# Bias and aggregate bias enter each output tile by a stacked matmul, and GpSimd's queue issues the row, bias, LoRA and mixing-weight loads

## The edit

The adds on VectorE of the bias (`add_agg`, first line) and of agg_b times the column sums (`add_agg`, loop) are gone, also for the router. In their place each output tile gets one more matmul of 128x128 by up to 438 columns (`bias_product`). Its stationary operand `agg_s` holds four bands of 32 partitions, made once from the aggregate (`aggregate`): the high part, the low part, and a one in one row each of the two bands for the bias. Its moving operand `stack` holds in the same bands the column sums and the bias, as high and low parts, made for each block by ScalarE (`hi_stack`) and VectorE (`lo_stack`). TensorE waits for `stack_done` before it starts the first batch of the next block. GpSimd's queue issues the loads of the mixing weights, the bias, the LoRA pieces and the rows, each behind a count of split weight tiles (`w_split`) or a store; they were issued by SyncE's queue, between the weight loads. LoRA pieces are split at steps 6 to 9 of the second loop, where it was 12 to 15.

```diff
@@ -59,8 +59,8 @@
 
 
-LORA_AFTER, BIAS_AFTER = 28, 33
-RES_AFTER = [30] + [(n + 1) * CHUNKS for n in range(1, LAST)] + [NW - 2]
+LORA_AFTER, BIAS_AFTER = 22, 17
+KERN_AFTER, ROWS_AFTER = 7, [27, 37]
 
 WARM_UP = 8
@@ -109,12 +109,16 @@
         w_raw = sb("w_raw", [P, WRAW, WMAX])
         res = sb("res", [P, 2, BATCH, WMAX])
-        bias_bc = sb("bias_bc", [P, DOUT])
         wsum = sb("wsum", [P, 2, WMAX])
-        wsum_bc = sb("wsum_bc", [P, 2, WMAX])
+        bias_raw = sb("bias_raw", [P, 2, WMAX])
+        stack = sb("stack", [P, 2, WMAX], F32R)
+        agg_s = sb("agg_s", [P, BATCH, CH], F32R)
+        agg_hi = sb("agg_hi", [P, BATCH * CH], F32R)
+        agg_lo = sb("agg_lo", [P, BATCH * CH])
+        pick = sb("pick", [P, 2])
+        att_rep = sb("att_rep", [KERN, BATCH, P])
         kern = sb("kern", [P, KERN, CH])
         mix = sb("mix", [P, BATCH, CH])
-        low = sb("low", [P, BATCH, RT])
         hw = sb("hw", [P, BATCH, ER])
         ident = sb("ident", [P, P])
...
@@ -140,6 +142,7 @@
         x_raw_in = [sem(f"x_raw_in{s}") for s in range(XRAW)]
         w_raw_in = [sem(f"w_raw_in{s}") for s in range(WRAW)]
+        lora_in = [sem(f"lora_in{i}") for i in range(LORA_PIECES)]
         x_hi_done = sem("x_hi_done")
         x_split = sem("x_split")
...
@@ -213,20 +218,13 @@
                 if i >= XRAW:
                     sp.wait_ge(x_split, i - XRAW + 1)
-                src = x_t[i, :, :] if i < CHUNKS else lora_b[:, (i - CHUNKS) * BANK:(i - CHUNKS + 1) * BANK]
-                sp.dma_start(x_item(i)[0], src).then_inc(x_raw_in[i % XRAW], 16)
+                sp.dma_start(x_item(i)[0], x_t[i, :, :]).then_inc(x_raw_in[i % XRAW], 16)
 
             def load_w(g):
                 if g >= WRAW:
                     sp.wait_ge(w_split, g - WRAW + 1)
                     sp.wait_ge(wsum_added, sums_after(g - WRAW))
                 sp.dma_start(w_item(g)[0], w_tiles[g // CHUNKS][g % CHUNKS, :, :]).then_inc(w_raw_in[g % WRAW], 16)
-
-            def load_res(n):
-                if n >= 2:
-                    sp.wait_ge(stored[n % 2], n // 2 * BATCH * 16)
-                sp.dma_start(res[:, n % 2, :, 0:NOUT[n]],
-                             x_rows[:, :, BASE[n]:BASE[n] + NOUT[n]].rearrange("b p n -> p b n")).then_inc(res_in[n % 2], 16)
 
             for g in range(NW):
@@ -237,15 +235,6 @@
                     sp.dma_start(b2_bc[:, :], b2.partition_broadcast(BATCH)).then_inc(small_in, 16)
                     sp.dma_start(bk[:, :], bias_k).then_inc(small_in, 16)
-                    sp.dma_start(brt_bc[:, :], b_router.partition_broadcast(P)).then_inc(small_in, 16)
-                if g == 8:
-                    sp.dma_start(kern[:, :, :], weight).then_inc(kern_in, 16)
-                if LORA_AFTER <= g < LORA_AFTER + LORA_PIECES:
-                    load_x(CHUNKS + g - LORA_AFTER)
-                if g == BIAS_AFTER:
-                    sp.dma_start(bias_bc[:, :], b_base.partition_broadcast(P)).then_inc(bias_in, 16)
-                if g in RES_AFTER:
-                    load_res(RES_AFTER.index(g))
 
             for n in (LAST - 1, LAST):
@@ -264,8 +253,48 @@
                                     base=0, pattern=[[-1, P]], channel_multiplier=1).then_inc(consts, 1)
             nc.gpsimd.memset(ranked[:, :, :, :], 0.0).then_inc(consts, 1)
+            nc.gpsimd.memset(bias_raw[:, 0, :], 0.0).then_inc(bias_zero, 1)
             for e in range(EXP):
                 nc.gpsimd.memset(inv_k[:, e:e + 1], 1.0 / (e + 1)).then_inc(consts, 1)
+
+            def load_bias(n):
+
+                half = slice(P // 2, P)
+                if n >= 2:
+                    pool.wait_ge(stack_done, 2 * (n - 1))
+                if n == 0:
+                    pool.wait_ge(bias_zero, 1)
+                    pool.dma_start(bias_raw[half, 0, ER:RT], b_router.partition_broadcast(P // 2)).then_inc(bias_in[0], 16)
+                pool.dma_start(bias_raw[half, n % 2, LEAD[n]:WIDTH[n]],
+                               b_base[BASE[n]:BASE[n] + NOUT[n]].partition_broadcast(P // 2)).then_inc(bias_in[n % 2], 16)
+
+            def load_lora(i):
+
+                col = i * BANK
+                pool.wait_ge(x_split, CHUNKS + i - XRAW + 1)
+                pool.dma_start(x_item(CHUNKS + i)[0], lora_b[:, col:col + BANK]).then_inc(lora_in[i], 16)
+
+            def load_rows(n):
+
+                if n >= 2:
+                    pool.wait_ge(stored[n % 2], n // 2 * BATCH * 16)
+                pool.dma_start(res[:, n % 2, :, 0:NOUT[n]],
+                               x_rows[:, :, BASE[n]:BASE[n] + NOUT[n]].rearrange("b p n -> p b n")).then_inc(res_in[n % 2], 16)
+
+            pool.wait_ge(w_split, KERN_AFTER)
+            pool.dma_start(kern[:, :, :], weight).then_inc(kern_in, 16)
+            pool.wait_ge(w_split, BIAS_AFTER)
+            for n in range(2):
+                load_bias(n)
+            for i in range(LORA_PIECES):
+                pool.wait_ge(w_split, LORA_AFTER + i)
+                load_lora(i)
+            for n in range(BLOCKS):
+                if n < 2:
+                    pool.wait_ge(w_split, ROWS_AFTER[n])
+                load_rows(n)
+                if n >= 2:
+                    load_bias(n)
 
 
@@ -275,7 +304,10 @@
             def hi_x(i):
                 raw, hi, _ = x_item(i)
-                act.wait_ge(x_raw_in[i % XRAW], (i // XRAW + 1) * 16)
+                if i < CHUNKS:
+                    act.wait_ge(x_raw_in[i % XRAW], (i // XRAW + 1) * 16)
+                else:
+                    act.wait_ge(lora_in[i - CHUNKS], 16)
                 copy(hi, raw).then_inc(x_hi_done, 1)
 
@@ -300,11 +332,15 @@
                 copy(wsum_hi[:, 0:WIDTH[n]], wsum[:, n % 2, 0:WIDTH[n]]).then_inc(wsum_hi_done, 1)
 
-            def copy_wsum(n):
+            def hi_stack(n):
+
+                slot, w, low, high = n % 2, WIDTH[n], slice(0, P // 2), slice(P // 2, P)
+                if n >= 2:
+                    act.wait_ge(out_done, nth(n - 2, BATCH - 1))
+                act.wait_ge(bias_in[slot], (n // 2 + 1 + (slot == 0)) * 16)
+                copy(stack[high, slot, 0:w], bias_raw[high, slot, 0:w]).then_inc(stack_hi, 1)
                 act.wait_ge(wsum_spread, n + 1)
-                if n >= 2:
-                    act.wait_ge(agg_added, nth(n - 2, BATCH - 1))
-                copy(wsum_bc[:, n % 2, 0:WIDTH[n]], ps[:, (n + 1) % 2, 0, 0:WIDTH[n]]).then_inc(wsum_ready, 1)
+                copy(stack[low, slot, 0:w], ps[low, (n + 1) % 2, 0, 0:w]).then_inc(stack_hi, 1)
 
             def store(n, b):
...
@@ -390,10 +426,18 @@
                 minus(wsum_lo[:, 0:w], wsum[:, n % 2, 0:w], wsum_hi[:, 0:w]).then_inc(wsum_split, 1)
 
+            def lo_stack(n):
+
+                slot, w, low, high = n % 2, WIDTH[n], slice(P // 4, P // 2), slice(3 * P // 4, P)
+                dve.wait_ge(stack_hi, 2 * n + 1)
+                minus(stack[high, slot, 0:w], bias_raw[high, slot, 0:w], stack[high, slot, 0:w]).then_inc(stack_done, 1)
+                dve.wait_ge(stack_hi, 2 * n + 2)
+                minus(stack[low, slot, 0:w], ps[low, (n + 1) % 2, 0, 0:w], stack[low, slot, 0:w]).then_inc(stack_done, 1)
+
             def soft_max():
 
                 dve.wait_ge(att_mm, 3)
-                dve.wait_ge(small_in, 48)
+                dve.wait_ge(small_in, 32)
                 nc.vector.tensor_tensor(out=lg[:, :], in0=ps[0:BATCH, 1, 0, 0:KERN], in1=b2_bc[:, :], op=ALU.add)\
                   .then_inc(soft_step, 1)
@@ -418,15 +462,32 @@
                                         in1=ident[0:KERN, 0:KERN].unsqueeze(1).broadcast_to([KERN, BATCH, KERN]),
                                         op=ALU.mult).then_inc(att_dve, 1)
+                nc.vector.tensor_copy(att_rep[:, :, :], att_t[:, :].unsqueeze(2).broadcast_to([KERN, BATCH, P])).then_inc(att_dve, 1)
+                for i in range(2):
+                    nc.vector.tensor_tensor(out=pick[:, i:i + 1], in0=ident[:, 64 * i:64 * i + 1],
+                                            in1=ident[:, 64 * i + 32:64 * i + 33], op=ALU.add).then_inc(agg_step, 1)
+
+            def aggregate():
+
+                rows = ps[:, 1, 1, 0:BATCH * CH]
+                nc.vector.tensor_copy(agg_hi[:, :], rows).then_inc(agg_step, 1)
+                dve.wait_ge(agg_step, 3)
+                minus(agg_lo[:, :], rows, agg_hi[:, :]).then_inc(agg_step, 1)
+                dve.wait_ge(agg_step, 4)
+                nc.vector.tensor_scalar(agg_lo[:, :], agg_lo[:, :], ident[:, 1:2], pick[:, 1:2], ALU.mult, ALU.add).then_inc(agg_step, 1)
+                dve.wait_ge(agg_step, 5)
+                nc.vector.scalar_tensor_tensor(out=agg_s[:, :, :].rearrange("p b o -> p (b o)"), in0=agg_hi[:, :].bitcast(F32),
+                                               scalar=pick[:, 0:1], in1=agg_lo[:, :], op0=ALU.mult, op1=ALU.add)\
+                  .then_inc(agg_ready, 1)
 
             def mix_kernels(k):
 
                 if k == 0:
                     dve.wait_ge(att_mm, 5)
```

(87 more changed lines are left out.)

## The computation

```python
h = gelu(cond @ W0 + b0); h = gelu(h @ W1 + b1)
att = softmax(h @ W2 + b2)                          # (32, 8)
agg_w = einsum('bk,koi->boi', att, weight)          # (32, 128, 128)
agg_b = att @ bias_k                                # (32, 128)
y = einsum('boi,bih->boh', agg_w, x) + agg_b[:, :, None]
base_out = einsum('bsd,od->bso', y, W_base) + b_base
logits   = einsum('bsd,ed->bse', y, W_router) + b_router
weights  = sparsemax(logits)
h = einsum('bsd,edr->bser', y, lora_A)
out = x + base_out + einsum('bser,bse,ero->bso', h, weights, lora_B)
```

## Where the time went without the edit

| | before |
|---|---|
| time, median of 3 runs | 246.71 us (245.41 to 247.62) |
| profiled execution: its own time | 247.26 us |
| profiled execution: span of the slowest core | 245.1 us |
| TensorE matmuls (PE) | 227.0 us busy, 93%, 1125 instructions |
| VectorE (DVE) | 156.9 us busy, 64% |
| ScalarE (ACT) | 75.0 us busy, 31% |
| GpSimd (POOL) | 1.2 us busy |
| bias load (b_base to all partitions) | 1024 KB, 13.2 us to landing |
| row load of 876 KB (x_rows) | 12.4 us to landing |
| LoRA pieces, 4 of 256 KB | 6.7 us to landing |

### One profiled run, no edit

How to read it: one execution, slowest core, us unless ns; L and a number is a source line. 1 busy time by engine, 2 the same in 40 slices (tenths; PEclk the granted TensorE clock), 3 DMA queues, 4 the chain that set the end, 5 groups by cost and what they waited for, 6 DMA issues and landing times.

```text
span 245.1 us, 3105 instructions; the slowest of 8 cores (239.7 to 245.1 us)
## 1 busy us (share of the span) xinstructions
PE 227.0 (93%) x1125; PEld 211.8 (86%) x1125; DVE 156.9 (64%) x315; ACT 75.0 (31%) x140; POOL 1.2 (0%) x15
## 2 busy tenths in 40 slices
PE   6999999999993599999999999999999999999950
PEld 4998998999993599989999999999999999999930
DVE  3599799999935998797754559744555938100120
ACT  4594965352324332402232162013225001000000
POOL 1000000000000000000000000000000000000000
PEclk9999999999998599999999999999999999999995
DMA  6799985468996264448995831566620061101110
GB/s 146 226 338 286 300 235 146 114 143 177 279 280 207 60 143 108 105 141 212 208 172 110 218 109 38 148 145 117 179 70 0 1 115 34 36 9 30 36 35 2
DMA packets 20679, 33.45 MB, mean 136 GB/s; under 512 B 2224, under 2 KB 17848, under 8 KB 20536
## 3 DMA queue, kind: packets, MB, share of 16 engines
q1 hardware_dynamic: 18936, 30.84, 49.7%
q10 hardware_dynamic: 1728, 2.41, 4.0%
HBM read 29.05 MB, written 4.19 MB: 136 GB/s over the span
## 4 chain that ended last, share of the span: by engine, by line
PE 61%; DVE 20%; DMA 11%; ACT 3%; SPq 1%; issue 1%; DVEq 0%
PE ps L571 20%; PE ps L572 20%; PE ps L573 20%; DMA w_raw<-in_w_tiles 8%; DVE wsum L380 5%; DVE w_lo L358 5%; DMA x_raw<-in_x_t 3%; DVE mix L436 3%; DVE x_lo L358 2%; DVE u_lo L358 1%; ACT x_hi L274 1%; ACT w_hi L274 1%; ACT L325 1%; ACT L315 1%; SPq L223 1%
## 5 line engine op out<-in xcount | busy, mean ns | idle before, releaser
L571 PE MATMUL ps<-w_hi,x_hi 128*128 128x436 f32 (+1 forms) x316 | 115.3, 365 | 0.0
L572 PE MATMUL ps<-w_lo,x_hi 128*128 128x436 f32 (+1 forms) x316 | 114.4, 362 | 0.0
L573 PE MATMUL ps<-w_hi,x_lo 128*128 128x436 f32 (+1 forms) x316 | 114.3, 362 | 0.0
L274 ACT ACTIVATE w_hi<-w_raw 128x436 fp32r<-128x436 f32 (+1 forms) x80 | 45.2, 569 | 96.4 <-PE ps L573 60.8
L358 DVE TENSOR_TENSOR w_lo<-w_raw,w_hi 128x436 fp32r<-128x436 f32 (+1 forms) x80 | 48.7, 610 | 40.1 <-ACT w_hi L274 40.1
L571 PEld LDWEIGHTS ps<-w_hi,x_hi 128*128 128x128 f32 x316 | 59.9, 190 | 3.4
L573 PEld LDWEIGHTS ps<-w_hi,x_lo 128*128 128x128 f32 x316 | 59.8, 189 | 3.6
L572 PEld LDWEIGHTS ps<-w_lo,x_hi 128*128 128x128 f32 x316 | 59.8, 189 | 3.3
L380 DVE TENSOR_TENSOR wsum<-wsum,w_raw 128x436 f32<-128x436 f32 (+1 forms) x70 | 42.5, 608 | 0.0
L274 ACT ACTIVATE u_hi<-ps 128x436 fp32r<-128x436 f32 (+1 forms) x20 | 9.3, 535 | 43.1 <-PE ps L573 41.6
L510 DVE TENSOR_TENSOR res<-ps,res 128x436 f32<-128x436 f32 (+3 forms) x21 | 11.6, 560 | 16.3 <-PE ps L573 15.7
(11 more groups left out here) (84 smaller groups left out, 91.2 us busy)
## 6 DMA issues: line engine op xcount, KB each, us to landing
w_raw<-in_w_tiles SPq DMA_DIRECT2D x48, 218.0 KB, 4.2
w_raw<-in_w_tiles SPq DMA_DIRECT2D x32, 219.0 KB, 5.1
x_raw<-in_x_t SPq DMA_DIRECT2D x16, 256.0 KB, 5.7
res<-in_x_rows SPq DMA_DIRECT2D x3, 872.0 KB, 6.6
out<-res SPq DMA_DIRECT2D x7, 218.0 KB, 4.5
x_raw<-in_lora_b SPq DMA_DIRECT2D x4, 256.0 KB, 6.7
bias_bc<-in_b_base SPq DMA_DIRECT2D x1, 1024.0 KB, 13.2
res<-in_x_rows SPq DMA_DIRECT2D x1, 876.0 KB, 12.4
```

Of the source, the lines that this page charges most:

```text
L274: return nc.scalar.activation(dst, src, ACT.Copy)
L571: mm(dst, a_hi, m_hi, start=start, stop=False)
L572: mm(dst, a_hi, m_lo, start=False, stop=False)
L573: return mm(dst, a_lo, m_hi, start=False, stop=stop)
```

## Measured

New time over old: 1.105, so slower.

The changed kernel takes 272.86 us (median of four runs, 272.31 to 273.09) where the kernel before takes 247.17 us in the same comparison: a ratio of 1.105, 95% interval 1.0989 to 1.1111, or 25.7 us more. The profiled execution has a span of 270.9 us on its slowest core. One run each of two kernels further down (269.09 us with the LoRA loads earlier, 261.22 us of the kernel before with 24 more matmuls) was in a slower state, in which one die shows a lower granted clock than the other, and is left out of their medians.

What follows compares the result with a forecast made beforehand. TensorE, busy 93% of the span, was taken to bound the kernel. Stall 18 + added matmuls 4.5 - router gap 6.4 + later borders 1 made +17, so 264 us, range 253 to 271.

Steps and rivals of the forecast that it cites:

- The stall at the start of block 1: TensorE at block 1's border at 49 us, VectorE's stack of block 0 ready near 67 us: 18 us lost.
- The LoRA pieces: VectorE, ahead of block 0's stack: waits for late-issued pieces 0 and 2 cost some 5 us together.
- The added matmuls: On TensorE: 20 output matmuls cost 4.0 us and four narrow router ones about 0.5 us, 4.5 us in the sum.
- The wait for the router: TensorE's gap at 76 to 82 us given back as the router's result comes early; 6.4 us subtracted.
- Waits at the later borders: TensorE at block borders after the first: short waits, 1 us in the sum.
- The clock, taken as even: TensorE after a gap: the clock dip moves with the gap; no term of its own in the sum.

## Review

### Why the direction was right and the size too small

**The main cause of the 25.7 us.** Each block's first matmul now waits until VectorE has split the stack of the block before, and VectorE reaches that instruction late in its ordered list, twice. TensorE stood still for 18.5 us at about 49 to 68 us and for 5.1 us at about 115 to 121 us, and ran at the low clock after each. With the stack of block 0 moved to VectorE's step 3, the LoRA loads issued 5 weight tiles earlier, and VectorE's part of the stack of block 1 moved to its step 10, the kernel took 247.39 us against 247.3 us of the kernel before: these waits, and the low clock behind them, are what made the change slower. That kernel still does the added matmuls, some 4 us of TensorE; it pays for them with a shorter wait for the router (1.6 us, where the kernel before waits 6.4 us) and no low clock behind it, so without the stalls the change is level and not faster. The move of the first stack alone gave 11.3 us, the earlier LoRA loads alone 5.4 us, the move of the second stack alone 6.6 us.

**The stall at the start of block 1, right.** The prediction said that TensorE would be at this border at 49 us, that the stack would be ready near 67 us, and that 18 us would be lost. The trace has 67.8 us and a wait of 18.5 us. It could be read from the kernel before: its VectorE ended the mixing kernels only at 56.7 us while ScalarE already read the finished block at 49.1 us. Nothing waited for VectorE there, so the backlog cost nothing and no list of waits showed it; the change hung a new wait on it.

**The LoRA pieces, right.** The prediction put the stalls for pieces issued one weight tile ahead of their use at some 5 us together, for the first and the third piece. VectorE idled 4.7 us in front of them, 3.2 us of it for the first and 0.6 and 0.9 us for the next two, so the total was right and its parts were not even, and with the loads issued 5 tiles earlier TensorE's longest wait fell to 13.6 us.

**The added matmuls, right.** 4.0 us for 20 wide ones and 0.5 us for the narrow ones were set down. The kernel before with 24 more took 3.4 us more, interval 2.2 to 4.4 us, and its TensorE was busy 4.4 us more. No run shows the 0.5 us by itself.

**The wait for the router, right in size, for a reason that holds only in part.** It was to vanish, 6.4 us, because the router's result would be early, and it did: the changed kernel has no wait for `hw`, the router's result on VectorE. But the result is early only against TensorE, which comes late. VectorE starts to write `hw` at 91.62 us where the kernel before did at 81.50 us, and TensorE, held up by the stall, asks for it only at 98.83 us. With the three edits, where no long stall holds TensorE up, VectorE starts on `hw` at 79.41 us, 2.1 us earlier than before, and 1.6 us of wait are left. How much of the 2.1 us comes from the loads that moved and how much from the router's shorter work on VectorE was not separated.

**Waits at the later borders, mis-sized: 1 us was put down, 6.1 us measured.** This is the first step that failed. The prediction gave one small sum for all the later borders and no row for it. That holds where VectorE's step 14 runs beside TensorE's step 14. In block 1 the kernel has VectorE run four steps behind: its step 11 adds the output tile that TensorE makes in its own step 15. So VectorE's step 14, with the stack, comes after TensorE's last step of the block: TensorE began its last matmul at 115.41 us, VectorE began its second stack subtraction at 120.02 us, and TensorE waited 5.1 us. The constant for this lag (`BEHIND = 4`) and the steps that use it stood in the code. With this one piece of VectorE's work moved to step 10, the wait was gone and the kernel took 266.24 us instead of 272.86 us. The other two borders cost 0.5 us each, as forecast.

**The clock, taken as even: 0 us was put down, 3.4 us measured.** This is the second. The prediction said of the dip of the clock after a gap that it "moves with it". But one gap became two, and each cost more. After the first, 16 matmuls took 6.0 us instead of 3.2; after the second, 12 took 4.4 us instead of 2.4; before, four narrow and 6 wide ones took 3.0 us instead of 1.6. That makes 2.8 + 2.0 - 1.4 = 3.4 us. In the first 4 us after each stall the granted clock is 0.50, the 1.2 GHz level. The matmuls at 68.42 and 68.79 us start 0.37 us apart where the steady stretch of the kernel before has 0.198 us (253 matmuls in 50 us). The Trainium skill (TensorE: Matmul & The Clock Gate, "Wait — 56ns, not 53.3ns?") puts the spacing of matmuls on a cold array at the columns divided by 1.2 GHz. For 438 columns that is 0.365 us, and the trace agrees.

The sum with measured terms: 18.5 + 6.1 for the waits, 3.4 for the clock, 3.4 for the matmuls, less 6.4 for the router's wait, is 25.0 us against 25.7 us measured; with the 4.4 us of TensorE's busy time for the matmuls it is 26.0 us. That it comes so near is in part luck, as the price of the matmuls is uncertain by 1 us. The prediction was 264 us, 8.9 us short of 272.86 us; the two terms that failed are 5.1 us and 3.4 us, together 8.5 us.

**GpSimd's queue as a cause: refuted as far as tried.** In the kernel with all three edits the rows, bias, LoRA pieces and mixing weights still come by GpSimd's queue, and it is level with the kernel before. What cost time was when a load was issued, not by whom. The Trainium skill (Trainium Kernel Development and Optimization, "Key Constraints") says that DMAs issued from the SyncE, ScalarE and GpSimd queues run on the same 16 DMA engines and that another queue saves only the issue time. No run here shows the engines of each queue apart, but nothing measured speaks against it. Whether the loads on SyncE's queue would do better with the same order was not tried.

**Still open.** The separate gains of the three edits add up to 23.3 us, and together they give 25.5 us. The likely reason is that the move of the first stack alone uncovered a wait of 4.6 us for u_lo (the low part of block 0's sum u, also made by VectorE), which is gone in the kernel with all three; the two together without the third were not run.

### What to carry to other kernels

When a change gives the busiest engine a new thing to wait for, put down for each place the time at which it arrives there and the time at which the producer reaches that instruction in its own ordered list; do so for every place, as one border here cost 18.5 us, one 5.1 us and two 0.5 us. An engine that is 54% busy over the span can be 18 us behind at the one point that counts. A load that is issued on the progress of the engine that needs it must be issued its whole landing time ahead (the four LoRA pieces here were read 3.8 to 6.1 us after their issue), and each new stall of TensorE is priced with the slow matmuls behind it.

### What was not expected of the hardware

- Low clock after a stall cost from 1.4 to 2.8 us. The stall of 18.5 us was followed by the largest loss (2.8 us), one of 5.1 us by 2.0 us, and one of 6.4 us in the kernel before by 1.4 us, so the loss was not in proportion to the stall. Around a stall of 1.6 us, in the kernel with all three edits, the granted clock stayed at 1.00.
- VectorE took 0.61 us for a subtraction on 32 partitions by 438 columns (the stack) and 0.61 us for one on 128 partitions by 438 (w_lo). The quarter-height operands of the stack saved VectorE nothing per instruction; the saving came from their number, two for a block where the adds before took one of 1.97 us and four of 0.67 us.
